# Attention loop of a hybrid block: order of uses, projection and scores, and the form of the output projection

**Profile.** How to read it: one execution, slowest core, us unless ns; L and a number is a source line. 1 busy time by engine, 2 the same in 40 slices (tenths; PEclk the granted TensorE clock), 3 DMA queues, 4 the chain that set the end, 5 groups by cost and what they waited for, 6 DMA issues and landing times. The chain is left out here.

```text
span 345.9 us, 4509 instructions; the slowest of 8 cores (337.5 to 345.9 us)
## 1 busy us (share of the span) xinstructions
PE 315.1 (91%) x1451; PEld 130.5 (38%) x1451; DVE 236.5 (68%) x536; ACT 242.6 (70%) x313; POOL 123.2 (36%) x119
## 2 busy tenths in 40 slices
PE   5896599998799999999899999999999799889995
PEld 2353112222132232231222332333353798654465
DVE  3695767763666676678877878796379477856733
ACT  2561789996699999998999998898378202611760
POOL 0151656656346556444344334334144102000000
PEclk9675589999899999999999999999999899989999
DMA  6566689672010000010000000010000000000001
GB/s 133 144 138 151 184 182 317 175 209 87 30 32 1 30 32 14 17 32 30 1 32 30 0 32 30 1 31 2 0 0 2 0 2 1 0 2 0 2 2 30
DMA packets 17786, 18.51 MB, mean 54 GB/s; under 512 B 2401, under 2 KB 14178, under 8 KB 17762
## 3 DMA queue, kind: packets, MB, share of 16 engines
q1 hardware_dynamic: 17762, 18.21, 19.5%
HBM read 13.23 MB, written 4.98 MB: 53 GB/s over the span
## 5 line engine op out<-in xcount | busy, mean ns | idle before, releaser
L683 POOL TENSOR_TENSOR r_m<-r_m,r_l 128x512 f32<-128x512 f32 x64 | 81.7, 1276 | 104.4 <-ACT r_l L823 104.4
L823 ACT ACTIVATE r_l<-r_l 128x1536 f32<-128x1536 f32 (+2 forms) x65 | 94.5, 1456 | 0.0
L846 DVE COPY r_m<-ps_second 128x512 f32<-128x512 f32 x64 | 44.3, 691 | 42.8 <-PE ps_second L710 38.5
L742 PE MATMUL ps_g<-r_m,kv 128*64 128x512 f32 x256 | 70.1, 626 | 0.0
L742 PE MATMUL ps_g<-r_l,kv 128*64 128x512 f32 x256 | 70.1, 626 | 0.0
L808 ACT ACTIVATE r_l<-ps_l 128x1024 f32<-128x1024 f32 x64 | 64.5, 1008 | 1.0 <-PE ps_l L710 1.0
L814 ACT ACTIVATE r_l<-r_l 128x512 f32<-128x512 f32 x64 | 40.3, 629 | 24.7 <-DVE r_l L854 24.6
L885 DVE TENSOR_TENSOR r_m<-r_l,ps_first 128x512 f32<-128x512 f32 x64 | 43.7, 683 | 6.1 <-ACT r_l L823 6.0
L854 DVE TENSOR_TENSOR r_l<-r_m,ps_first 128x512 f32<-128x512 f32 x64 | 44.0, 687 | 2.2
L710 PE MATMUL ps_first<-qk_st 64*128 64x512 bf16 x64 | 25.5, 398 | 12.9 <-DVE r_m L885 5.5
L710 PEld LDWEIGHTS ps_first<-qk_st 64*128 64x128 bf16 x64 | 5.9, 93 | 66.5 <-issue 65.2
(11 more groups left out here) (167 smaller groups left out, 321.8 us busy)
## 6 DMA issues: line engine op xcount, KB each, us to landing
rq_rep<-rq_scr SPq DMA_DIRECT2D x16, 256.0 KB, 3.3
qk_st<-qk_scr SPq DMA_DIRECT2D x3, 512.0 KB, 8.2
qk_scr<-parts SPq DMA_DIRECT2D x2, 672.0 KB, 4.8
qk_st<-qk_scr SPq DMA_DIRECT2D x1, 1024.0 KB, 7.6
qk_st<-qk_scr SPq DMA_DIRECT2D x6, 128.0 KB, 2.3
qk_st<-qk_scr SPq DMA_DIRECT2D x3, 256.0 KB, 4.3
qk_scr<-parts SPq DMA_DIRECT2D x2, 384.0 KB, 8.6
qk_scr<-parts SPq DMA_DIRECT2D x3, 224.0 KB, 5.7
```

The costliest lines, as they stand in the source:

```text
L683: nc.gpsimd.tensor_tensor(r, r, product[:, k % L_SLOTS, :], ALU.mult).then_inc(first_inverted, 1)
L742: last = nc.tensor.matmul(ps_g[a * KV:(a + 1) * KV, n % 2, :], kv[:, hp, a, j, :], r[:, a, :], start=j == 0, stop=j == SEQ_TILES - 1)
L823: nc.scalar.activation(r, r, ACT.Exp, scale=-1.0).then_inc(inverted, 1)
L846: nc.vector.tensor_copy(r_m[:, k % M_SLOTS, 0, :], ps_second[:]).then_inc(second_copied, 1)
```

**Starting point.**

| what | value |
|---|---|
| median of 3 runs | 346.66 us (343.5 to 349.72) |
| profiled execution, its own time | 347.71 us |
| its span on the slowest core (core 6) | 345.9 us |
| spans of the eight cores | 337.5 to 345.9 us |
| mean granted TensorE clock, core 6 | 0.941 |
| busy: PE, ACT, DVE, POOL | 315.1, 242.6, 236.5, 123.2 us |
| L742 r x kv matmuls (the uses) | 70.1 + 70.1 us, 256 + 256 instructions |
| L772 projection matmuls, 128x128 | 25.7 us, 128 instructions |
| L846 VectorE copy of the second score | 64 times, 691 ns; idle before 42.8 us, 38.5 of it for the scores of L710 |
| L823 / L808 / L814 ScalarE, means | 1456 / 1008 / 629 ns, 64 or 65 times each |

**Task.**

```python
x = x + attn_a(layernorm(x))      # 4 batches x 1024 tokens x 128
x = x + ffn(layernorm(x))         # 16 experts, top 4, and a shared one
x = x + attn_b(layernorm(x))
x = x + ffn(layernorm(x))

def attn_a(x):                    # H = 16 heads of 8
    q, k, v = split(x @ w_qkv + b_qkv)
    q, k = elu(q) + 1, elu(k) + 1
    num   = einsum('bhid,bhjd->bhij', rope(q), rope(k))
    denom = einsum('bhid,bhjd->bhij', q, k)
    out   = einsum('bhij,bhjd->bhid', num / denom, v)
    return out @ w_out + b_out
```

**Change tried.** In each turn of the loop TensorE's order becomes: the uses of both tiles, then the projection, then the scores of both tiles. Instead of 128x128 projections with `gq` stationary, the output weights are stationary in two column halves and 256 tokens of `gq` are moving, so `ps_y` holds the result turned, for the first seven pairs of a half; VectorE copies it (`yT`), TensorE turns it back by a product with the identity, and the eighth pair is projected on top of it in the old form. `ps_first` gets a third bank, still filled two turns ahead, and `ps_g` has one bank in place of two. `rotate` moves from turn 2 to turn 1, and VectorE's copy of the second score moves ahead of it and of the layer norm and routing steps.

```diff
--- before.py
+++ after.py
@@ -122,9 +122,9 @@
 TURNS = [divmod(k, ROUND_TURNS) for k in range(ROUNDS * ROUND_TURNS)]
 LAG = 2
-ROTATE_TURN, PROJECT_TURN = 2, 3
-
-M_BANKS = 2
+ROTATE_TURN, PROJECT_TURN = 1, 3
+
+M_BANKS, M_AHEAD = 3, 2
 L_SLOTS, M_SLOTS, GQ_SLOTS = 4, 6, 4
@@ -142,13 +142,15 @@
-PROJECT_AT = {divmod((n + 1) * ROUND_TURNS + PROJECT_TURN + t, ROUND_TURNS): (n, [t])
-              for n in range(PAIRS - 1) for t in range(BT)}
-PROJECT_AT[PAIRS, PROJECT_TURN] = (PAIRS - 1, range(BT))
-for piece, turn in enumerate([*range(10), 11, 12]):
-    PROJECT_AT[divmod((PAIRS + 4) * ROUND_TURNS + turn, ROUND_TURNS)] = (PAIRS + piece // 2,
-                                                                         range(BT)[of_half(piece % 2)])
-PROJECT_AT[ROUNDS - 1, ROUND_TURNS - 1] = (ROUNDS - 2, range(BT))
+PROJECT_AT = {divmod((n + 1) * ROUND_TURNS + PROJECT_TURN + 2 * half, ROUND_TURNS): (n, half)
+              for n in range(PAIRS - 1) for half in range(2)}
+for piece in range(12):
+    PROJECT_AT[divmod((PAIRS + 4) * ROUND_TURNS + piece, ROUND_TURNS)] = (PAIRS + piece // 2, piece % 2)
+for half in range(2):
+    PROJECT_AT[ROUNDS - 1, ROUND_TURNS - 2 + half] = (ROUNDS - 2, half)
+
+
+LAST_PAIR_AT, LAST_PAIR_COPY_AT = (PAIRS, PROJECT_TURN), (PAIRS, 2)
 def hybrid_kernel(nc, x_in, w_qkv, b_qk, b_v, w_out, b_out, Wq, bq, Wk, bk, Wv, bv, Wo, bo, gamma, beta,
@@ -212,7 +214,7 @@
                   v, stacks, first, wo_loaded)
         with nc.Block() as block:
             f = Experts(nc, sb, sem, ffn, x, ident, eps, len(later))
-            attend_a(nc, block, sem, wo, bias_out, wo_loaded, first, later, x, rk, v, stacks, f)
+            attend_a(nc, block, sem, ident, wo, bias_out, wo_loaded, first, later, x, rk, v, stacks, f)
             finish(nc, block, sem, f, att_b, x, ident, eps, out_dram, stored)
@@ -588,7 +590,7 @@
                         project(1, i)
-def attend_a(nc, block, sem, wo, bias_out, wo_loaded, wo_loads, weight_loads, x, rk, v, stacks, f):
+def attend_a(nc, block, sem, ident, wo, bias_out, wo_loaded, wo_loads, weight_loads, x, rk, v, stacks, f):
@@ -605,11 +607,13 @@
         product = r_l[:, :, M_PRODUCT, :]
         gq = sb("gq", [P, GQ_SLOTS, BLK])
+        yT = sb("yT", [P, BLK])
+
         ps_l = ctx.enter_context(nc.psum_tensor("ps_l", [P, 2, BLK], F32))
         ps_second = ctx.enter_context(nc.psum_tensor("ps_second", [P, BLK], F32))
         ps_first = ctx.enter_context(nc.psum_tensor("ps_first", [P, M_BANKS, BLK], F32))
-        ps_g = ctx.enter_context(nc.psum_tensor("ps_g", [P, 2, BLK], F32))
+        ps_g = ctx.enter_context(nc.psum_tensor("ps_g", [P, BLK], F32))
         ps_y = ctx.enter_context(nc.psum_tensor("ps_y", [P, BLK], F32))
         l_scores, l_logs = sem("l_scores"), sem("l_logs")
@@ -618,7 +622,7 @@
         first_inverted, second_inverted = sem("first_inverted"), sem("second_inverted")
         used, bias_added = sem("used"), sem("bias_added")
         kv_ready, gq_ready = sem("kv_ready"), sem("gq_ready")
-        projected, x_added = sem("projected"), sem("x_added")
+        projected, yT_copied, x_added = sem("projected"), sem("yT_copied"), sem("x_added")
         def used_in(k, a):
@@ -735,11 +739,11 @@
                     if n < PAIRS:
                         pe.wait_ge(kv_ready, KV_PIECES * (n + 1))
-                    if n >= 2:
-
-                        pe.wait_ge(gq_ready, n - 1)
+                    if n >= 1:
+
+                        pe.wait_ge(gq_ready, n)
                 for a in range(2):
-                    last = nc.tensor.matmul(ps_g[a * KV:(a + 1) * KV, n % 2, :], kv[:, hp, a, j, :], r[:, a, :],
+                    last = nc.tensor.matmul(ps_g[a * KV:(a + 1) * KV, :], kv[:, hp, a, j, :], r[:, a, :],
                                             start=j == 0, stop=j == SEQ_TILES - 1)
                 last.then_inc(used, 1)
@@ -756,7 +760,7 @@
                 pe.wait_ge(inverted, k + 2)
                 use(n, 2 * i + 1, r_l[:, (k + 1) % L_SLOTS, L_HEADS])
-            def project(n, tiles):
+            def project(n, half):
                 u, hp = divmod(n, PAIRS)
                 if n == 0:
@@ -764,39 +768,56 @@
                     pe.wait_ge(wo_loaded, 16 * len(wo_loads))
                 pe.wait_ge(gq_ready, n + 1)
-                if hp == 0 and u > 0 and 0 in tiles:
+                if hp == 0 and u > 0 and half == 0:
                     pe.wait_ge(x_added, u)
                     pe.wait_ge(f.ex_ready, u)
-                for t in tiles:
+                tok = slice(half * BLK // 2, (half + 1) * BLK // 2)
+                for a in range(2):
+                    cols = slice(a * D // 2, (a + 1) * D // 2)
+                    last = nc.tensor.matmul(ps_y[cols, tok], wo[:, hp, cols], gq[:, n % GQ_SLOTS, tok],
+                                            start=(hp == 0 and half == 0), stop=hp == PAIRS - 2,
+                                            skip_group_check=True)
+                if half == 1:
+                    last.then_inc(projected, 1)
+
+            def project_last(u):
+
+                n = u * PAIRS + PAIRS - 1
+
+                pe.wait_ge(yT_copied, u + 1)
+                for t in range(BT):
+                    nc.tensor.matmul(ps_y[:, t * P:(t + 1) * P], yT[:, t * P:(t + 1) * P], ident[:],
+                                     start=t == 0, stop=False, skip_group_check=True)
+                pe.wait_ge(gq_ready, n + 1)
+                for t in range(BT):
                     last = nc.tensor.matmul(ps_y[:, t * P:(t + 1) * P], gq[:, n % GQ_SLOTS, t * P:(t + 1) * P],
-                                            wo[:, hp, :], start=(hp == 0 and t == 0), stop=hp == PAIRS - 1,
-                                            skip_group_check=True)
-                if BT - 1 in tiles:
-                    last.then_inc(projected, 1)
-
-            for k in range(-M_BANKS, len(TURNS) + LAG):
+                                            wo[:, PAIRS - 1, :], start=False, stop=True, skip_group_check=True)
+                last.then_inc(projected, 1)
+
+            for k in range(-M_AHEAD, len(TURNS) + LAG):
                 if k >= LAG:
                     use_m(k - LAG)
+                    use_l(k - LAG)
+                if k >= 0 and k < len(TURNS) and TURNS[k] in PROJECT_AT:
+                    project(*PROJECT_AT[TURNS[k]])
                 if -1 <= k < len(TURNS) - 1:
                     l_score(k + 1)
-                if k >= LAG:
-                    use_l(k - LAG)
-                if k + M_BANKS < len(TURNS):
-                    m_score(k + M_BANKS)
+                if k + M_AHEAD < len(TURNS):
+                    m_score(k + M_AHEAD)
                 if k < 0 or k >= len(TURNS):
                     continue
                 n, i = TURNS[k]
-                if (n, i) in PROJECT_AT:
-                    project(*PROJECT_AT[n, i])
+                if (n, i) == LAST_PAIR_AT:
+                    project_last(0)
                 if (n, i) == TURN_AT:
                     pe.wait_ge(x_added, 1)
                     f.turn(pe, 0, ps_y)
                 if (n, i) == GATE_AT:
                     f.gates(pe, 0, ps_y)
-            project(ROUNDS - 1, range(BT))
+            project_last(1)
         @block.scalar
         def _(act):
@@ -861,8 +882,13 @@
                 if n >= GQ_SLOTS:
                     dve.wait_ge(projected, n - GQ_SLOTS + 1)
-                nc.vector.tensor_tensor(gq[:, n % GQ_SLOTS, :], ps_g[:, n % 2, :], rq_rep[:, n % 2, :],
+                nc.vector.tensor_tensor(gq[:, n % GQ_SLOTS, :], ps_g[:], rq_rep[:, n % 2, :],
                                         ALU.mult).then_inc(gq_ready, 1)
+
+            def copy_projected(u):
+
+                dve.wait_ge(projected, PAIRS * u + PAIRS - 1)
+                nc.vector.tensor_copy(yT[:], ps_y[:]).then_inc(yT_copied, 1)
             def add(u):
@@ -884,11 +910,15 @@
                 dve.wait_ge(inverted, k + 1)
                 nc.vector.tensor_tensor(r_m[:, k % M_SLOTS, 1, :], product[:, k % L_SLOTS, :],
                                         ps_first[:, k % M_BANKS, :], ALU.mult).then_inc(second_inverted, 1)
+                if k + 2 < len(TURNS):
+                    copy_second(k + 2)
                 n, i = TURNS[k]
                 if i == ROTATE_TURN and n >= 1:
                     rotate(n - 1)
                 if (n, i) == ADD_AT:
                     add(0)
+                if (n, i) == LAST_PAIR_COPY_AT:
+                    copy_projected(0)
                 if (n, i) in STATISTICS_AT:
                     dve.wait_ge(x_added, 1)
@@ -899,9 +929,8 @@
                     f.normalize(dve, 0, NORMALIZE_AT.index((n, i)))
                 if (n, i) >= ROUTE_FROM:
                     next(routing, None)
-                if k + 2 < len(TURNS):
-                    copy_second(k + 2)
             assert next(routing, "ended") == "ended"
+            copy_projected(1)
             rotate(ROUNDS - 1)
             add(1)
```

**Estimate beforehand.** TensorE and ScalarE were taken to bind almost together in the attention loop. Terms of -10 - 2 + 15 + 1.5 gave about +4 us, little less than 351 us; likeliest 350 us, between 341 and 360.

**Effect.** Change in run time: +3.0%.

| | before | changed |
|---|---|---|
| device time, median of 4 runs | 347.33 us (343.5 to 349.72) | 356.9 us (355.43 to 357.87) |
| ratio, 95% interval | | 1.0301 (1.0243 to 1.0359): slower |
| profiled execution, its own time | 347.71 us | 355.43 us |
| its span, mean granted clock, on the slowest core | 345.9 us, 0.941 (core 6) | 353.7 us, 0.921 (core 0) |
| busy: PE, ACT, DVE, POOL | 315.1, 242.6, 236.5, 123.2 us | 301.0, 240.5, 230.7, 122.9 us |

What follows compares the result with a forecast made beforehand.

Steps and rivals of the forecast that it cites:

- The wait for the rotation: Attention loop, first use of a pair: ScalarE stalls 1.1 us per pair for its paired score, 15 times, about 15 us.
- TensorE's own gap: In every pair, from TensorE's last score to the rotation: it idles nearly 3 us.
- What the change saves in a turn: Attention loop: ScalarE's 0.16 us wait for VectorE's product goes in each of 64 turns, about 10 us.
- ScalarE's floor: One turn of the attention loop: 3.07 us less 0.16 us of idling leaves ScalarE 2.91 us.
- The copy moved ahead of the routing steps: Second half, where routing steps delay VectorE: some 2 us more of ScalarE's wait removed.
- The sum of these two: Attention loop: about 10 and some 2 us saved against about 15 us of stalls at the rotation.
- the likeliest case: Whole kernel: 350 us, no change by the 2% bound.
- the strongest rival: TensorE's clock after each pair's gap: about 1 us more per pair, 364 us; no separate chance, slower by over 2% 0.35.
- no change: Whole kernel: time within 2% of the kernel before, chance 0.50.
- slower: Whole kernel: slower than before by over 2%, chance 0.35.
- The turning of the result: Turning the projected result back: adds 1 us in the loop and 0.5 us at the end.
- The 0.5 us forecast for the end: End of the kernel: turning the result adds 0.5 us there.

**Why the prediction was right or wrong.**

The main cause: with one r x kv bank, the first use of each pair waits for the rotation of the pair before, which stands on VectorE behind the wait for turn 1's reciprocals and behind a copy. TensorE then idles 1.85 us per pair. In about a third of the pairs TensorE's clock falls behind that gap, which costs 1.65 us more. With only this rotation moved ahead of that wait, and all else of the change kept, the kernel took 335.72 us, 2.6% less than the kernel before (interval 1.7 to 3.5%), where the changed kernel with 356.9 us takes 3.0% more; the mean span of the eight cores went from 350.8 to 328.6 us.

**The wait for the rotation: right.** The prediction worked out that ScalarE would wait 1.1 us per pair for its paired score. At full clock it waits 1.04 us. With the rotation put ahead of the copy alone, 0.6 us earlier, the wait was 0.44 us, and a pair took 11.81 instead of 12.40 us. TensorE's own gap, put at nearly 3 us, is 1.85 us.

**What the change saves in a turn: right in kind, too small.** The prediction took 2.91 us as ScalarE's floor, 0.16 us under the turn of before. Where nothing holds ScalarE it needs 2.80 us (11.19 us per pair, with the rotation moved ahead of the wait). The term was mis-sized because the recorded end of the exponential was taken as the earliest start of the next instruction; that starts about 0.1 us before it (recorded 1.49 us, 1.37 us from start to start). The saving is 12.32 - 11.19 = 1.13 us in a pair where the prediction had 4 x 0.16 = 0.64. Over the 14 pairs other than round 3 it is 15.6 us in the mean of the eight cores, where the prediction had some 12 us in all. The copy moved ahead of the routing steps did help as forecast in kind: ScalarE's wait for the product went from 24.7 to 9.4 us.

**The sum of these two: near, in part by luck.** At full clock 12.40 - 11.19 = 1.21 us are lost per pair, against 1.13 saved: a pair takes 12.40 us, and it took 12.32 before. The prediction had 1.1 lost against 0.64 saved; the cost came out nearly as forecast, the saving larger, and these pairs come out even. The five pairs after round 9, with routing in them, do so too, 63.9 us before and 63.8 after on a core without a fall. So the bare wait would have left the time near the likeliest case of 350 us. With the gaps of 13 pairs filled by products that add zero, the mean span is 343.2 to 344.9 us, some 4 to 5 us above that of the kernel before; in the profiled executions 3.2 us of it lie in rounds 1 to 3, where the late load is.

**The clock: the step that failed.** The sum had no term for it; the clock stood only as the strongest rival, with 1 us in each of 15 pairs and 364 us in all. It was the rival that came, at about half of that size. A fall shows as a wait of ScalarE above 1.6 us for the paired score behind the gap: the changed kernel has 42 in the 120 gaps of its eight cores, 5.25 per core, and the kernel before has none. What they have beyond the wait of the same pair at full clock (0.68 to 1.05 us) comes to 7.9 us per core, of the 8.9 us by which the mean span of the profiled executions grew (340.9 to 349.8 us). With TensorE kept busy in the gaps of 13 pairs, by products that add zero, ScalarE still waited 18.0 us in all, but the falls were gone in these pairs, outside round 3 with its late load; the mean span came down by some 6 to 8 us, and the one comparable run took 349.86 us, about the forecast. With six pairs filled, 19 falls in 40 pairs became none in the five of these rounds that no late load disturbs. The time of 356.9 us lay in the range of 341 to 360, but "no change" had 0.50 and "slower" 0.35, and "slower" came, for the reason that the sum left out: with a gap in every pair, and a clock that had fallen around the one gap there was before, the fall belonged into the sum.

**The turning of the result: small, as said.** The pair behind it took 13.98 us instead of 13.47, 0.5 us more where 1 us was forecast, and ScalarE's wait there grew from 0.34 to 1.07 us. The 0.5 us forecast for the end was not read apart.

The Trainium skill, "TensorE: Matmul & The Clock Gate", section "HAM oscillation — how this bites in real kernels", tells of a loop in which a wait in each step throttles TensorE again and again; this trace agrees in kind, though here the fall came behind only 42 of 120 gaps. The Trainium skill, "TensorEngine Tiling (Array Packing)", section "Key Properties", says that a change of tiling mode drains TensorE; the trace agrees with the grouping's gain, as two adjacent uses take 1.87 us to the start of the score behind them, and before, with a score between them, 1.02 us each.

What stays open: which gaps of the same 1.85 us bring a fall and which do not. And giving up the second bank in the kernel before, with the rotation a turn earlier and the old order, made the kernel 2.4% slower (352.97 us) without such a gap on TensorE: the mean of the eight cores lost 2.5 us over 14 pairs (in an ordinary one because VectorE's copy starts later, behind a rotation that waits for the last use), and 3.9 us in round 3, where the rotation waits for the load of its queries. The gap of 1.85 us comes from the one bank together with the new order: there a pair's last use ends at 137.96 us and TensorE is through with its scores at 138.93 us, while the rotation starts only at 139.95 us; in the old order the rotation starts as the last use ends and TensorE reaches the next first use after it. Which part each of the other edits has in the saving was not tried apart.

**What to carry to other kernels.**

When a double buffer is given up, find what frees the single one, and look at what that instruction stands behind on its own in-order engine: here moving one VectorE instruction ahead of a wait that it didn't need took the kernel from 3.0% above the kernel before to 2.6% below it. A recurring gap on TensorE can have two prices, the wait and the clock, and the second can be the larger (1.65 us against 1.21 us in a pair where the clock fell); if an earlier trace shows the clock falling around one gap, put the fall into the sum of every new gap. A loop that gets faster meets its loads earlier, so part of a gain can go into a load: here one round took 21.5 us instead of 13.65 in the mean of the eight cores.

**What the runs showed of the hardware.**

- The same gap of 1.85 us was followed by a fall of TensorE's clock to the lower level for about 3 us in some pairs and not in others, on the same core in neighbouring pairs: behind 20 of 48 such gaps in rounds 2 and 4 to 8. In the five rounds 9 and 11 to 14, with gaps of 1.1 to 1.9 us, no core's clock fell. With the rotation ahead of the copy only, no fall followed any of 88 gaps of 0.5 to 1.3 us, and six followed eight gaps of 2.18 us. With products of a zero matrix in the gap, 19 falls in 40 pairs became none.
- ScalarE starts an instruction about 0.1 us before the recorded end of the one before it (1.49 us recorded, 1.37 us to the next start). A floor is read from starts in a stretch where the engine never waits, not from ends.
